# The output bias moved from TensorE's one-pass matmuls to VectorE additions on the scaled residual

**Profile.** How to read it: one execution, slowest core, us unless ns; L and a number is a source line. 1 busy time by engine, 2 the same in 40 slices (tenths; PEclk the granted TensorE clock), 3 DMA queues, 4 the chain that set the end, 5 groups by cost and what they waited for, 6 DMA issues and landing times.

```text
span 475.7 us, 9079 instructions
## 1 busy us (share of the span) xinstructions
PE 437.7 (92%) x2992; PEld 324.4 (68%) x2992; DVE 286.1 (60%) x836; ACT 292.7 (62%) x801; POOL 239.2 (50%) x434
## 2 busy tenths in 40 slices
...
GB/s 225 265 235 83 334 387 49 178 134 0 46 95 306 45 108 299 81 48 1 89 90 259 142 88 286 70 2 1 0 47 285 27 111 68 1 1 0 1 88 90
DMA packets 49362, 55.50 MB, mean 117 GB/s; under 512 B 2019, under 2 KB 34851, under 8 KB 49316
## 3 DMA queue, kind: packets, MB, share of 16 engines
...
## 4 chain that ended last, share of the span: by engine, by line
PE 79%; DVE 9%; POOL 6%; ACT 2%; issue 2%; DMA 1%; DVEq 0%; ACTq 0%; POOLq 0%
PE gen L741 61%; PE attn L741 7%; PE gen L891 6%; DVE xr L569 3%; PE gen L752 3%; DVE um L556 2%; DVE stat L575 2%; POOL xn L437 1%; POOL x_in L403 1%; POOL r L391 1%; PE gen L809 1%; DMA x_in<-in_x 1%; POOL u_rs L418 1%; PE gen L806 1%; DVE stat L487 1%
## 5 line engine op out<-in xcount | busy, mean ns | idle before, releaser
L450 POOL TENSOR_SCALAR prob<-prob,p_inv 128x256 f32<-128x256 f32 x128 | 60.3, 490 | 71.0 <-DVE p_inv L590 71.0
L585 DVE TENSOR_REDUCE neg_max<-attn 128x4 f32<-128x1024 f32 x32 | 38.9, 1217 | 54.4 <-PE attn L741 54.4
L709 ACT ACTIVATE prob<-attn,neg_max 128x256 f32<-128x256 f32 x128 | 59.1, 488 | 5.6 <-DVE neg_max L585 5.2
L741 PE MATMUL gen<-n,wk 128*128 128x256 f32 (+1 forms) x320 | 61.2, 338 | 0.0
L741 PE MATMUL gen<-wv,n 128*128 128x512 f32 x128 | 60.4, 596 | 0.0
L741 PE MATMUL gen<-vx,mb 128*128 128x129 f32 x384 | 54.0, 279 | 3.9 <-DVE mb L515 3.7
L741 PEld LDWEIGHTS gen<-vx,mb 128*128 128x128 f32 x384 | 48.4, 192 | 9.9 <-issue 4.9
L741 PEld LDWEIGHTS gen<-n,wk 128*128 128x128 f32 x320 | 49.1, 191 | 6.9 <-issue 3.0
L741 PE MATMUL gen<-xq_t,kx_t 128*128 128x256 f32 (+1 forms) x256 | 52.1, 330 | 0.0
L515 DVE SCALAR_TENSOR_TENSOR mb<-gen,mb 128x384 f32<-128x384 f32 x64 | 34.9, 551 | 27.8 <-PE gen L741 26.7
L741 PEld LDWEIGHTS gen<-xq_t,kx_t 128*128 128x128 f32 x256 | 43.8, 190 | 10.1 <-issue 6.3
...
## 6 DMA issues: line engine op xcount, KB each, us to landing
...
```

The costliest lines, as they stand in the source:

```text
L450: ins = pool.tensor_scalar(prob[:, b, s, u], prob[:, b, s, u], p_inv[:, b, j, u, i:i + 1], 1.0, ALU.mult, ALU.mult)
L585: dve.tensor_reduce(neg_max[:, b, j].rearrange("p u i -> p (u i)"), attn[n % 2][:].rearrange("p u (i k) -> p u i k", i=2), AX.X, ALU.max, ...
L709: ins = act.activation(prob[:, b, 2 * j + i, u], attn[n % 2][:, u, i * S:(i + 1) * S], ACT.Exp, bias=neg_max[:, b, j, u, i:i + 1], accum_o ...
L741: return pe.matmul(dst, lhs, rhs, start=first, stop=last, skip_group_check=True)
```

**Timings so far.**

| what | value |
|---|---|
| median of 3 runs | 478.28 us (477.91 to 478.36) |
| the profiled execution's own time | 477.5 us |
| its span in the profile | 475.7 us |
| PE (TensorE matmul) busy | 437.7 us, 92% |
| ACT (ScalarE) busy | 292.7 us, 62% |
| DVE (VectorE) busy | 286.1 us, 60% |
| POOL (GpSimd) busy | 239.2 us, 50% |
| the chain that ended last | PE 79%, DVE 9%, POOL 6%, ACT 2%, issue 2%, DMA 1% |
| granted TensorE clock, mean | 0.986 |

**Reference program.**

```python
x = x + _L0_xattn_ref(_layernorm(x), ctx_1024, ctx_1024, ...)
x = x + _L0_ffn_ref(_layernorm(x), ...)

# the end of _L0_ffn_ref; its x is the second block's input, layer-normed, and is added again
for e in range(e_cnt):
    sl = slice(e * n, (e + 1) * n)
    m = d // 2 ** e
    xm = attn_out[:, sl, :m]
    out = jnp.einsum('bnm,om->bno', xm, o_w[:m, :m]) + o_b[:m]
    pad = d - m
    if pad:
        out = jnp.pad(out, ((0, 0), (0, 0), (0, pad)))
    outs.append(out + x[:, sl, :])
```

**Change tried.** The bias is written by four DMAs into a zeroed tile `o_bias` of 128x2x512 in the layout of `xr`. A new step `ob` on VectorE adds this tile to one batch's half of `xr` once `x12` has scaled it. TensorE's step `o` has its `ones_r` matmuls taken out. All the lists in `PLAN` are new; the sync list also puts the small constants, and the first half of the context rows (`0.ldvx.0`), ahead of the first transposed context (`0.ldkx`).

```diff
 # sync list, its beginning
-        0.ldx.0 0.ldx.1 0.gatec 0.ldkx 0.ldvx.0 1.ldx.0 1.ldx.1 1.ldkx 0.ldw.0 0.ms 2.ldx.0 0.mb.0 0.mb.1 0.ldvx.1 2.ldx.1 0.vecs 1.ms 1.mb.0 1.mb.1
+        0.ldx.0 0.gatec 0.ldx.1 0.ldvx.0 0.vecs 0.ldkx 1.ldx.0 1.ldx.1 1.ldkx 0.ldvx.1 0.ms 2.ldx.0 0.mb.0 0.mb.1 2.ldx.1 0.ldw.0 1.ms 0.ldxr 1.mb.0
...
 # vector list, its end
-        6.s.0.1 6.pn.0.1 6.s.1.0 6.s.1.1 6.pn.1.0 6.pn.1.1 7.s.0.0 7.pn.0.0 7.s.0.1 7.pn.0.1 7.s.1.0 7.s.1.1 7.pn.1.0 7.pn.1.1 6.o.0 6.o.1 7.o.0 7.o.1
+        6.s.1.1 6.ob.1 7.ob.0 6.pn.1.0 6.pn.1.1 7.s.0.0 7.s.0.1 7.pn.0.0 7.s.1.0 7.pn.0.1 7.s.1.1 7.pn.1.0 7.pn.1.1 6.o.0 6.o.1 7.ob.1 7.o.0 7.o.1
...
 # sync
             def vecs_step(p):
                 sp.dma_start(vec[:], vecs).then_inc(consts_in, 16)
                 sp.dma_start(on_row[:], on_scale.partition_broadcast(P)).then_inc(consts_in, 16)
-                sp.dma_start(ob_raw, o_b).then_inc(consts_in, 16)
+                sp.wait_ge(bias_zeroed, 1)
+                for e in range(E):
+                    rows = slice(TE * (e % 2), TE * (e % 2 + 1))
+                    sp.dma_start(o_bias[rows, e // 2, 0:D >> e], o_b[:, 0:D >> e].partition_broadcast(TE)).then_inc(bias_in, 16)
...
 # vector
-            ob_zeroed = own.mark(dve.memset(ob_r[:].bitcast(F32), 0.0))
-            ones_zeroed = own.mark(dve.memset(ones_r[:].bitcast(F32), 0.0))
...
+            dve.memset(o_bias[:], 0.0).then_inc(bias_zeroed, 1)
...
+            def ob(p, b):
+                dve.wait_ge(x12_ready, 2 * p + b + 1)
+                if p == 0 and b == 0:
+                    dve.wait_ge(bias_in, N_BIAS)
+                v = xr[p % 2][:, b * T:(b + 1) * T]
+                biased[p] = own.mark(dve.tensor_tensor(v, v, o_bias[:], ALU.add))
+
             def o(p, k):
                 src = bank.filled(("o", k), p)
-                dve.wait_ge(x12_ready, 2 * p + 2)
+                own.after(biased[p])
...
 # tensor
             def o(p, k):
...
                 n = D >> k
-                mm(dst[:, 0:n], ones_r[:], ob_r[:, 0:n], True, False)
                 w = slice(k * P, (k + 1) * P)
                 inputs = [a0[:, w], a1[:, w], a23[:, 0], a23[:, 1]][0:C >> k]
                 for c, tokens in enumerate(inputs):
-                    ins = mm(dst[:, 0:n], tokens, wo[:, c, 0:n], False, c == len(inputs) - 1)
+                    ins = mm(dst[:, 0:n], tokens, wo[:, c, 0:n], c == 0, c == len(inputs) - 1)
                 if k == 1:
                     for b in range(PB):
                         late = dst[:, S + b * P:S + (b + 1) * P]
-                        mm(late, ones_r[:], ob_r[:, 0:P], False, False)
-                        ins = mm(late, a0[:, S + b * P:S + (b + 1) * P], wo[:, 0, 0:P], False, True)
+                        ins = mm(late, a0[:, S + b * P:S + (b + 1) * P], wo[:, 0, 0:P], True, True)
                 full(ins)
```

More of the change, by code:

```diff
@@ L49 @@
     "tensor": """
[L50 to L69, removed]
@@ L70 @@
-        7.u.1.3 6.k.0 6.q.0 6.v.0 6.k.1 6.v.1 6.k.2 6.q.1 6.s.0.0 6.k.3 6.v.2 6.s.0.1 6.s.1.0 6.v.3 7.nt.0 7.nt.1 6.s.1.1 6.pt.0.0 6.pt.0.1 7.q.0
-        7.k.0 7.q.1 6.pt.0.2 7.k.1 6.pt.0.3 7.k.2 6.pt.1.0 7.s.0.0 6.pt.1.1 7.k.3 6.pt.1.2 6.pv.0 7.s.0.1 6.pt.1.3 7.s.1.0 6.pv.1 7.pt.0.0 7.v.0
-        7.pt.0.1 7.v.1 7.pt.0.2 7.s.1.1 7.pt.0.3 7.v.2 7.pt.1.0 6.o.0 7.pt.1.1 7.v.3 7.pt.1.2 6.o.1 7.pt.1.3 7.pv.0 7.pv.1 7.o.0 7.o.1
+        0.xt.0.0 0.xt.0.1 0.xt.1.0 0.xt.1.1 0.gate 0.gsum 1.xt.0.0 1.xt.0.1 1.xt.1.0 1.xt.1.1 1.gate 0.cols 1.gsum 0.sx.0.0 0.sx.0.1 0.sx.0.2 0.sx.0.3
@@ new lines @@
+        0.u.0.0 0.u.0.1 0.sx.1.0 0.u.0.2 0.sx.1.1 0.u.0.3 0.sx.1.2 0.u.1.0 0.sx.1.3 0.u.1.1 0.u.1.2 0.u.1.3 2.xt.0.0 1.cols 2.xt.0.1 2.xt.1.0 1.sx.0.0
+        2.xt.1.1 2.gate 1.u.0.0 1.sx.0.1 2.gsum 1.sx.0.2 1.sx.0.3 1.u.0.1 1.u.0.2 1.sx.1.0 1.u.0.3 1.sx.1.1 1.sx.1.2 1.u.1.0 1.sx.1.3 1.u.1.1 2.cols
+        0.nt.0 1.u.1.2 0.nt.1 1.u.1.3 0.v.0 0.v.1 0.k.0 0.q.0 0.k.1 0.v.2 3.xt.0.0 0.q.1 0.k.2 3.xt.0.1 0.k.3 0.s.0.0 0.s.0.1 2.sx.0.0 3.xt.1.0 0.v.3
+        3.xt.1.1 2.u.0.0 0.s.1.0 0.s.1.1 1.nt.0 2.sx.0.1 1.nt.1 3.gate 2.sx.0.2 1.q.0 1.k.0 0.pt.0.0 1.q.1 1.k.1 0.pt.0.1 1.k.2 1.s.0.0 0.pt.0.2 1.k.3
@@ new lines @@
+        0.pt.0.3 2.u.0.1 0.pt.1.0 1.s.0.1 3.gsum 0.pt.1.1 2.sx.0.3 0.pt.1.2 2.u.0.2 0.pt.1.3 1.s.1.0 0.pv.0 1.s.1.1 0.pv.1 2.sx.1.0 2.u.0.3 0.o.0
+        1.pt.0.0 0.o.1 2.u.1.0 2.sx.1.1 1.v.0 3.cols 2.sx.1.2 1.pt.0.1 2.u.1.1 2.sx.1.3 2.u.1.2 1.pt.0.2 2.u.1.3 1.v.1 1.pt.0.3 4.xt.0.0 1.v.2
+        1.pt.1.0 4.xt.0.1 1.v.3 3.sx.0.0 1.pt.1.1 4.xt.1.0 1.pt.1.2 4.xt.1.1 1.pt.1.3 1.pv.0 4.gate 1.pv.1 3.sx.0.1 3.u.0.0 4.gsum 3.sx.0.2 1.o.0
+        3.sx.0.3 3.u.0.1 3.sx.1.0 2.nt.0 3.u.0.2 2.nt.1 1.o.1 3.u.0.3 3.sx.1.1 3.u.1.0 3.sx.1.2 3.u.1.1 3.sx.1.3 3.u.1.2 2.k.0 3.u.1.3 2.q.0 2.k.1
@@ new lines @@
+        2.v.0 2.q.1 2.v.1 2.s.0.0 2.v.2 5.xt.0.0 2.k.2 4.cols 5.xt.0.1 2.k.3 5.xt.1.0 2.v.3 5.xt.1.1 2.s.0.1 5.gate 2.s.1.0 4.sx.0.0 3.nt.0 4.sx.0.1
+        3.nt.1 2.s.1.1 5.gsum 3.k.0 2.pt.0.0 3.q.0 3.k.1 2.pt.0.1 3.q.1 3.k.2 2.pt.0.2 4.u.0.0 3.k.3 2.pt.0.3 3.s.0.0 2.pt.1.0 4.sx.0.2 2.pt.1.1
+        4.u.0.1 2.pt.1.2 4.sx.0.3 2.pt.1.3 3.s.0.1 2.pv.0 3.s.1.0 2.pv.1 4.u.0.2 4.sx.1.0 2.o.0 5.cols 2.o.1 4.u.0.3 4.sx.1.1 3.pt.0.0 3.s.1.1
+        4.sx.1.2 4.u.1.0 4.sx.1.3 4.u.1.1 3.v.0 4.u.1.2 6.xt.0.0 4.u.1.3 3.v.1 3.pt.0.1 3.v.2 3.pt.0.2 6.xt.0.1 3.v.3 5.sx.0.0 3.pt.0.3 6.xt.1.0
@@ new lines @@
+        3.pt.1.0 6.xt.1.1 3.pt.1.1 5.sx.0.1 6.gate 3.pv.0 3.pt.1.2 5.sx.0.2 3.pt.1.3 6.gsum 5.u.0.0 3.pv.1 5.sx.0.3 5.u.0.1 3.o.0 4.nt.0 3.o.1 5.u.0.2
+        4.v.0 5.sx.1.0 5.u.0.3 5.sx.1.1 4.nt.1 5.u.1.0 5.sx.1.2 5.u.1.1 5.sx.1.3 4.v.1 5.u.1.2 6.cols 5.u.1.3 4.v.2 4.q.0 4.k.0 4.q.1 4.k.1 7.xt.0.0
+        4.k.2 4.s.0.0 7.xt.0.1 6.sx.0.0 4.k.3 6.sx.0.1 7.xt.1.0 4.v.3 4.s.0.1 7.xt.1.1 4.s.1.0 6.u.0.0 5.nt.0 6.u.0.1 5.nt.1 4.s.1.1 7.gate 5.q.0
+        5.k.0 5.q.1 6.sx.0.2 7.gsum 4.pt.0.0 5.k.1 5.s.0.0 4.pt.0.1 5.k.2 4.pt.0.2 6.sx.0.3 4.pt.0.3 6.u.0.2 4.pt.1.0 5.k.3 4.pt.1.1 6.sx.1.0 4.pt.1.2
@@ new lines @@
+        6.u.0.3 4.pt.1.3 4.pv.0 5.s.0.1 4.pv.1 5.s.1.0 6.sx.1.1 5.s.1.1 7.cols 4.o.0 6.u.1.0 4.o.1 6.u.1.1 6.sx.1.2 5.v.0 6.sx.1.3 5.pt.0.0 6.u.1.2
+        5.pt.0.1 5.v.1 6.u.1.3 5.pt.0.2 5.v.2 5.pt.0.3 5.pt.1.0 5.v.3 5.pt.1.1 7.sx.0.0 5.pt.1.2 5.pt.1.3 5.pv.0 5.pv.1 7.u.0.0 7.sx.0.1 5.o.0
+        7.sx.0.2 5.o.1 7.sx.0.3 7.u.0.1 7.sx.1.0 7.u.0.2 7.sx.1.1 7.u.0.3 7.sx.1.2 6.nt.0 7.u.1.0 6.nt.1 7.u.1.1 7.sx.1.3 7.u.1.2 7.u.1.3 6.q.0 6.k.0
+        6.q.1 6.k.1 6.v.0 6.k.2 6.v.1 6.k.3 6.s.0.0 6.v.2 6.s.0.1 6.s.1.0 6.v.3 7.nt.0 7.nt.1 6.s.1.1 6.pt.0.0 6.pt.0.1 7.k.0 7.q.0 6.pt.0.2 7.k.1
@@ L73 @@
+        6.pt.0.3 7.k.2 6.pt.1.0 7.q.1 6.pt.1.1 7.k.3 6.pt.1.2 7.s.0.0 6.pt.1.3 7.s.0.1 6.pv.0 7.s.1.0 6.pv.1 7.s.1.1 7.pt.0.0 7.v.0 7.pt.0.1 7.v.1
+        7.pt.0.2 7.v.2 7.pt.0.3 7.v.3 7.pt.1.0 6.o.0 7.pt.1.1 6.o.1 7.pt.1.2 7.pt.1.3 7.pv.0 7.pv.1 7.o.0 7.o.1
     """,
     "scalar": """
-        0.xt.0.0 0.xt.0.1 0.xt.1.0 0.xt.1.1 0.gate 0.gsum 0.lsg 1.xt.0.0 1.xt.0.1 1.xt.1.0 1.xt.1.1 0.cols 1.gate 1.gsum 1.lsg 0.dec.0.0 0.dec.0.1
-        0.dec.0.2 0.dec.0.3 0.dec.1.0 0.dec.1.1 0.u.0.0 0.u.0.1 0.dec.1.2 0.u.0.2 0.u.0.3 0.u.1.0 0.dec.1.3 0.u.1.1 0.u.1.2 0.u.1.3 2.xt.0.0 1.cols
@@ L77 @@
[L77 to L96, removed]
@@ L97 @@
-        7.pt.0.0 7.s.1.0 7.v.0 7.pt.0.1 7.v.1 7.pt.0.2 7.s.1.1 7.pt.0.3 7.v.2 7.pt.1.0 7.pt.1.1 7.pt.1.2 7.v.3 7.pt.1.3 7.pv.0 7.pv.1
+        0.xt.0.0 0.xt.0.1 0.xt.1.0 0.xt.1.1 0.gate 0.gsum 0.lsg 1.xt.0.0 1.xt.0.1 1.xt.1.0 1.xt.1.1 1.gate 1.gsum 0.cols 1.lsg 0.dec.0.0 0.dec.0.1
+        0.dec.0.2 0.dec.0.3 0.dec.1.0 0.u.0.0 0.u.0.1 0.dec.1.1 0.u.0.2 0.dec.1.2 0.dec.1.3 0.u.0.3 0.u.1.0 0.u.1.1 0.u.1.2 0.u.1.3 2.xt.0.0 1.cols
+        1.dec.0.0 2.xt.0.1 1.dec.0.1 1.dec.0.2 2.xt.1.0 1.dec.0.3 2.xt.1.1 1.dec.1.0 2.gate 1.u.0.0 1.dec.1.1 2.gsum 1.dec.1.2 2.lsg 1.dec.1.3 1.u.0.1
@@ new lines @@
+        1.u.0.2 1.u.0.3 1.u.1.0 1.u.1.1 2.cols 0.nt.0 1.u.1.2 1.u.1.3 0.nt.1 0.v.0 0.v.1 0.k.0 0.q.0 0.v.2 0.k.1 3.xt.0.0 0.q.1 3.xt.0.1 2.dec.0.0
+        0.k.2 0.k.3 0.s.0.0 0.s.0.1 3.xt.1.0 3.xt.1.1 0.v.3 2.u.0.0 2.dec.0.1 1.nt.0 1.nt.1 2.dec.0.2 3.gate 0.s.1.0 0.s.1.1 2.dec.0.3 1.q.0 2.dec.1.0
+        0.pt.0.0 1.k.0 1.k.1 1.q.1 2.dec.1.1 0.pt.0.1 0.pt.0.2 2.dec.1.2 1.k.2 1.k.3 0.pt.0.3 2.u.0.1 0.pt.1.0 1.s.0.0 3.gsum 0.pt.1.1 1.s.0.1
+        0.pt.1.2 0.pt.1.3 2.u.0.2 3.lsg 0.pv.0 0.pv.1 2.u.0.3 1.s.1.0 1.s.1.1 1.pt.0.0 2.dec.1.3 2.u.1.0 1.v.0 3.cols 1.pt.0.1 2.u.1.1 1.pt.0.2
@@ new lines @@
+        2.u.1.2 2.u.1.3 1.v.1 1.pt.0.3 3.dec.0.0 3.dec.0.1 3.dec.0.2 3.dec.0.3 4.xt.0.0 1.v.2 4.xt.0.1 1.pt.1.0 1.v.3 1.pt.1.1 4.xt.1.0 3.dec.1.0
+        1.pt.1.2 4.xt.1.1 1.pt.1.3 1.pv.0 4.gate 1.pv.1 3.u.0.0 4.gsum 3.dec.1.1 3.u.0.1 4.lsg 2.nt.0 3.dec.1.2 3.u.0.2 2.nt.1 3.u.0.3 3.u.1.0 3.u.1.1
+        3.dec.1.3 3.u.1.2 3.u.1.3 2.k.0 2.k.1 2.q.0 2.v.0 2.v.1 2.q.1 2.s.0.0 2.v.2 5.xt.0.0 2.k.2 4.cols 5.xt.0.1 4.dec.0.0 5.xt.1.0 2.k.3 4.dec.0.1
```

(25 more changed lines are left out.)

72 lines of the change are left out of this document (37 added, 35 removed).

**Predicted.** The prediction took TensorE to bound the kernel where the change acts. It summed 478.3 us less about 4.9 for the matmuls plus 0.5 for the additions and later context load to 473.8 us, range 470.3 to 478.2.

**Outcome.** Run time went up by 0.9%.

The changed kernel took 481.80 us (median of 16 runs), the kernel before 477.02 us on the same chip: a ratio of 1.009, 95% interval 1.007 to 1.0109. It is slower by about 0.9%, where 0.9% faster was forecast.

The account below looks back on a forecast made before the run.

Parts of the forecast that it names:

- the new orders can move the time either way by one or two us: All the new instruction lists: they could shift the time by one or two us in either direction.
- the late context load: At the start: the later context load, together with the additions, was let take back 0.5 us.
- The matmuls' share: TensorE's output steps: removing bias matmuls gains 0.5 to 0.7 us a pair, 4.0 to 5.7 us over eight pairs.
- The additions themselves: VectorE: 16 additions of 128x1024 at 1.1 to 1.2 us each, some 18 to 19 us, most of it hidden.
- The rival that was named: Additions queued ahead of VectorE work TensorE needs; half waited for, 8.8 us against 4.9 gained, 482 us; slower overall 0.14.

**Why the prediction was wrong.**

The prediction forecast 473.8 us (its terms as written add up to 473.9); the kernel took 481.80 us, 0.9% slower than before. The main cause lies in the new instruction lists: GpSimd's list put one step behind another that waits, and TensorE waited 9.24 us for it at the start. Putting that one step back ahead of the other won 3.6 of the 4.8 us that the change had lost.

**What failed: "the new orders can move the time either way by one or two us".** This term had no row behind it, and the orders were the main cause. With the new lists on the old code, bias matmuls and all, the kernel took 484.50 us against 477.79 us: the lists cost 6.7 us, over three times the allowance, and more than the whole expected gain. In the changed kernel, putting two places in the lists right turned 0.9% slower into 0.4% faster, 0.75% by the first and 0.57% by the second.

- GpSimd's list put the scaling of pair 2's second batch behind the first pair's step of reciprocal square roots. It started at 56.63 us in place of 45.80 and took 4.67 us in place of 1.52; TensorE waited 9.24 us for it and then ran at the lower clock level for a while (1.49 us for four matmuls that took 0.82 before). With these two neighbouring steps exchanged, and nothing else, the kernel took 478.22 us, ratio 1.0015: 3.6 of the 4.8 us that were lost.
- The sync list put the first context rows and the broadcast constants, the four loads of the bias among them, ahead of the first transposed context, which the first gate matmul needs. That matmul waited 0.99 us for it in the profile of the change and 3.06 us in that of the exchange. With the exchange and this load put first, the kernel took 475.78 us, ratio 0.9958 (0.994 to 0.9977), faster than before. The profile of that run shows the wait gone, but not how the gain reached the end.

The second place is not of the lists alone. With the new lists and the old bias, which needs one small load in place of the four, the context load was issued at 5.42 us in place of 7.57, and the first gate matmul did not wait for it in the profile. So of the 6.7 us that the lists cost in that kernel about half is the late scaling, if it cost there what it cost in the changed one; what makes up the rest stays open.

The prediction named the late context load and gave it, together with the additions, 0.5 us without a row; the order of GpSimd's steps it did not hold against the trace at all.

**The matmuls' share was too large.** It was put at 4.9 us, 0.5 to 0.7 us a pair. (The two matmuls of 128 columns, put at 0.1 us each without a row, hold 0.25 and 0.14 us from start to start in the pair before the last, at 457.55 and 457.99 us, so that reading gives 0.9 us a pair and not 0.7 at most.) At the end of the span, where nothing hides it, the 0.5 to 0.7 us holds: the last pair's output step took 4.98 us, and 5.56 us before (from 463.87 to the end of its last matmul at 469.43), 0.58 us less. But in all, taking them out and adding nothing gained 2.4 to 2.7 us with the old lists (474.96 us, ratio 0.9949); with the new lists the whole move gained 2.7 us. In that run with the old lists TensorE was idle 1.2 us more in the two stretches where it had been busy 100.00 and 99.67 of 100 us. That an engine is busy all of a stretch does not show how soon it would wait for another if its own work shrank.

**The additions themselves were priced nearly rightly; what they cost was not the same in the two sets of lists.** They took 20.9 us, 1309 ns each, for a forecast of 18 to 19. With the new lists they cost nothing that could be measured: 482.82 us without them, 481.80 with them. In the old lists, put behind score maxima, they gave back the whole gain: 478.14 us with them, 474.96 without, 0.55% by the ratios. So 0.5 us was enough for the additions in this kernel, though not for the context load that it was to cover as well, and far too little for the additions in the old lists. Whether their places or the rest of the lists make the difference was not separated. Part of it is GpSimd: in the old lists its `xn` operation took 888 ns on average with the additions and 790 without.

**The rival that was named did not happen.** It had TensorE wait for VectorE's queue behind additions, and its 482 us is close to the measured time by chance. The additions were not the loss, and the wait was for GpSimd, in a stretch (52.2 to 61.4 us) that comes before the first addition, at 101.9 us.

Why the scaling was slow as well as late can be seen in the timeline of the kernel after, with its two operations one by one (start us, duration us):

```profile
56.63 3.92 POOL L405 TENSOR_SCALAR x_in<-x_in,rstd,x_off 128x512 f32<-128x512 f32 x1
...
60.55 0.76 POOL L405 TENSOR_SCALAR x_in<-x_in,rstd,x_off 128x512 f32<-128x512 f32 x1
```

The first of the two lasts 3.92 us, the second 0.76. During the first VectorE runs the last of its `um` operations and all eight of the `xr` ones (57.74 to 59.92 us), each with two inputs in SBUF, and it ends 0.63 us after the last of them. That these held GpSimd up was not tested by itself. In the run with the two steps exchanged the scaling fell ahead of them and took 1.52 us, and a masking step of GpSimd that fell beside them took 3.52 us, where it took 1.22 us in the kernel after. The Trainium skill, "SBUF — State Buffer", section "SBUF: two separate sides", says that VectorE and GpSimd share one pair of SBUF ports, that a VectorE operation with two SBUF inputs and a GpSimd operation that reads SBUF exclude each other there, and that the one that starts second blocks fully. The trace agrees in kind, 4.67 us against 1.52 for the same two operations, with the hold lasting over a run of VectorE operations of 0.35 us each; it does not show the port itself.
